# Nesting the branches between the units of an attention, instead of placing them one behind the other

**Profile.** The page is one execution under the profiler, slowest core; times in us unless marked ns, Lnnn a source line. Parts: engine busy times, 40 slices in busy tenths (PEclk is TensorE's granted clock), DMA queues, the critical chain, the costliest instruction groups (busy, mean ns, idle before and its releaser), DMA issues. The chain is left out here.

```text
span 3210.7 us, 48004 instructions
## 1 busy us (share of the span) xinstructions
PE 2925.7 (91%) x18048; PEld 1172.8 (37%) x18048; DVE 1481.2 (46%) x3536; ACT 2332.2 (73%) x2586; POOL 214.9 (7%) x193
## 2 busy tenths in 40 slices
PE   1998998999999999999999999489999999999986
PEld 0221221222222222222222222266666666666654
DVE  6221220322441333232421311668888888866574
ACT  2999999999999999999999999223343334333332
POOL 0000000000000000000000000111111111111110
PEclk9999999999999999999999999699999999999998
DMA  3411111311211221111210110221122111111010
GB/s 115 141 41 36 59 39 36 101 37 35 89 37 35 83 68 42 57 42 43 69 55 28 45 42 21 81 66 53 53 78 66 59 59 59 46 56 50 26 47 21
DMA packets 125601, 177.69 MB, mean 55 GB/s; under 512 B 42248, under 2 KB 100616, under 8 KB 125128
## 3 DMA queue, kind: packets, MB, share of 16 engines
q1 hardware_dynamic: 122392, 172.53, 16.7%
q10 hardware_dynamic: 2992, 2.23, 0.2%
HBM read 107.62 MB, written 67.11 MB: 54 GB/s over the span
## 5 line engine op out<-in xcount | busy, mean ns | idle before, releaser
L717 ACT ACTIVATE probs<-ps 128x1024 f32<-128x1024 f32 x2048 | 1894.4, 1173 | 87.0 <-PE ps L456 83.6
L585 PE MATMUL ps<-probs,vals 128*32 128x512 f32 x8192 | 1094.2, 607 | 0.0
L456 PE MATMUL ps<-qT,kT 64*128 64x512 f16 x4096 | 730.3, 387 | 109.8 <-DMA kT<-split_dram 28.1
L456 PEld LDWEIGHTS ps<-qT,kT 64*128 64x128 f16 x4096 | 173.5, 93 | 1152.0 <-ACT probs L717 1025.3
L872 DVE COPY sums<-ps 128x512 f32<-128x512 f32 x64 | 44.3, 692 | 502.3 <-PE ps L585 502.3
L585 PEld LDWEIGHTS ps<-probs,vals 128*32 128x32 f32 x8192 | 162.0, 108 | 294.2 <-issue 232.8
L1310 PE MATMUL layers_ps<-yT,weight_mem 128*128 128x512 f32 x512 | 227.6, 595 | 11.2 <-ACT hT L1551 10.0
L1316 PE MATMUL layers_ps<-weight_mem,hT 128*128 128x256 f32 x1024 | 231.5, 380 | 0.0
L1578 ACT ACTIVATE gate<-layers_ps 128x512 f32<-128x512 f32 x96 | 57.3, 597 | 224.9 <-PE layers_ps L1464 224.8
L1316 PEld LDWEIGHTS layers_ps<-weight_mem,hT 128*128 128x128 f32 x1024 | 193.0, 190 | 29.8
L1464 PE MATMUL layers_ps<-n4T,weight_mem 128*128 128x512 f16 x768 | 176.7, 384 | 7.3 <-DVE n4T L1801 7.3
(11 more groups left out here) (224 smaller groups left out, 2607.6 us busy)
## 6 DMA issues: line engine op xcount, KB each, us to landing
split_dram<-parts SPq DMA_DIRECT2D x28, 768.0 KB, 3.7
qT<-split_dram SPq DMA_DIRECT2D x126, 128.0 KB
kT<-split_dram SPq DMA_DIRECT2D x126, 128.0 KB
heads_dram<-result SPq DMA_DIRECT2D x64, 128.0 KB, 7.4
q_in<-q_dram SPq DMA_DIRECT2D x16, 512.0 KB, 3.3
n_in<-n_dram SPq DMA_DIRECT2D x16, 512.0 KB, 3.4
x_in<-x_dram SPq DMA_DIRECT2D x16, 512.0 KB, 5.2
out_dram<-y_out SPq DMA_DIRECT2D x16, 512.0 KB, 4.3
```

The costliest lines, as they stand in the source:

```text
L456: last = nc.tensor.matmul(SCORES[slot][:, n * BANK:(n + 1) * BANK], kT[buf][rows, j * P:(j + 1) * P], qT[buf][rows, q0:q0 + BANK], start=T ...
L585: mm = nc.tensor.matmul(ACC[32 * c:32 * c + 32, :], vals[buf][:, j, :], probs[:, j % PROBS, c * BANK:(c + 1) * BANK], start=(j == 0), stop ...
L717: nc.scalar.activation(probs[:, j % PROBS, half * T // 2:(half + 1) * T // 2], SCORES[slot_of(at)], ACT.Exp, scale=OPERAND_SCALE ** -2).th ...
```

**Old kernel.**

- median of 3 runs: 3211.97 us
- profiled execution, its span: 3210.7 us
- PE (TensorE) busy: 2925.7 us, 91%
- ACT (ScalarE) busy: 2332.2 us, 73%
- DVE (VectorE) busy: 1481.2 us, 46%
- POOL (GpSimd) busy: 214.9 us, 7%
- exponentials (L717), first and last start: 68.7 and 2006.8 us
- DMA, instruction queues q8 and q14: 2.29 and 0.63 MB

**Computes.**

```python
def _L0_attn_ref(inputs, rotation_params, entangle_params):
    B, T, _ = inputs.shape                                   # 4, 2048, 256
    x = inputs.reshape(B, T, 16, 16).transpose(0, 2, 1, 3)
    q = x * rotation_params[None, :, None, :]
    k = x * entangle_params[None, :, None, :]
    v = x
    attn_scores = jnp.einsum('bhid,bhjd->bhij', q, k) * 0.25
    attn_weights = jax.nn.softmax(attn_scores, axis=-1)
    out = jnp.einsum('bhij,bhjd->bhid', attn_weights, v)
    return out.transpose(0, 2, 1, 3).reshape(B, T, EMBED_DIM)

x = L0_attn_inputs                                           # (4, 2048, 256)
x = x + _layernorm(_L0_attn_ref(_layernorm(x, axis=-1), rotation_params, entangle_params), axis=-1)
x = x + _layernorm(_L0_ffn_ref(_layernorm(x, axis=-1), ...), axis=-1)
x = x + _layernorm(_L1_attn_ref(_layernorm(x, axis=-1), ...), axis=-1)
x = x + _layernorm(_L1_ffn_ref(_layernorm(x, axis=-1), ...), axis=-1)
```

**Change tried.** Each unit's branch now tests for the safe case, and the flag is computed the other way round. The later units stand inside the safe branch of the earlier one, on TensorE and on VectorE. The Else part of unit i holds all units from i on with maxima, and the last half head.

```diff
-            for i, unit in enumerate(UNITS):
+            def units_from(i):
+
                 pe.wait_ge(flags_ready, i + 1)
                 pe.sem_inc(waited, 1)
-                is_general = pe.value_load(flags[0:1, i:i + 1], min_val=0, max_val=1)
-                with pe.If(is_general > 0):
-                    unit_of_heads(unit, True)
+                is_safe = pe.value_load(flags[0:1, i:i + 1], min_val=0, max_val=1)
+                with pe.If(is_safe > 0):
+                    unit_of_heads(UNITS[i], False)
+                    if i + 1 < len(UNITS):
+                        units_from(i + 1)
+                    else:
+                        second_half(NHD - 1, False)
                 with pe.Else():
-                    unit_of_heads(unit, False)
-            second_half(NHD - 1, False)
+                    for unit in UNITS[i:]:
+                        unit_of_heads(unit, True)
+                    second_half(NHD - 1, False)
+
+            units_from(0)
...
-                    ch.link(V.tensor_scalar(flags[:, unit:unit + 1], widest[:, 1, :], SAFE, None, ALU.is_gt))
+                    ch.link(V.tensor_scalar(flags[:, unit:unit + 1], widest[:, 1, :], SAFE, None, ALU.is_le))
...
-            for i, unit in enumerate(UNITS):
-                is_general = dve.value_load(flags[0:1, i:i + 1], min_val=0, max_val=1)
+            def units_from(i):
+
+                is_safe = dve.value_load(flags[0:1, i:i + 1], min_val=0, max_val=1)
                 steps_done = fch.n
-                with dve.If(is_general > 0):
-                    unit_of_heads(unit, True)
+                with dve.If(is_safe > 0):
+                    unit_of_heads(UNITS[i], False)
+                    if i + 1 < len(UNITS):
+                        units_from(i + 1)
+                    else:
+                        second_half(NHD - 1, False)
                 fch.n = steps_done
                 with dve.Else():
-                    unit_of_heads(unit, False)
-            second_half(NHD - 1, False)
+                    for unit in UNITS[i:]:
+                        unit_of_heads(unit, True)
+                    second_half(NHD - 1, False)
+
+            units_from(0)
             dve.wait_ge(weights_ready, 3)
```

**After the run.** Run time went down by 0.53%.

The changed kernel takes 3195.47 us (median of 5 runs, 3194.22 to 3196.79) against 3211.97 us for the kernel before: a ratio of 0.9947, with a 95% interval of 0.9935 to 0.996.

A forecast was written before the change was run, and what follows sets the result against it. The prediction took ScalarE's exponentials to bound attention. From 3212 us it took off 12.6 us at the entries and added 8.8 us for the exits: 3208 us, with 8 times in 10 between 3199 and 3215.

The forecast's parts named there:

- The gain at the entries: At four later unit entries in attention, ScalarE's whole loss of 3.16 us each goes: 12.6 us less.
- the three score slots ahead: In attention, score slots ahead cover TensorE gaps; a branch whose first side is taken, 0.88 us, is less than they cover.
- The exit: At attention's end, TensorE and VectorE leave five nested branches by successive jumps, 2.2 us each: 11 less 2.2, 8.8 us back.
- The 2.2 us hidden: Between VectorE's last work (2011.54) and the next block's start (2013.77), 2.2 us of the exit jumps are hidden.
- the other case: At attention's end, five exit jumps stay separate, giving 3208 us; joined into one, the time would be near 3200.
- The first entry: At the first unit's entry in attention, the gap hides behind the first operands' DMA; no gain was counted there.
- The way to the slower side: At attention's end, five exits cost 4.1 us each, 20.5 less 2.2: 18.3 us back, 3218 us; slower had chance 0.13.
- That no unit uses maxima: In attention, no group of heads needs maxima; scores run exactly 4096 times, so the wide Else parts aren't entered.

**Why the prediction was wrong.**

**The main cause.** On TensorE, a taken jump over the part with maxima holds the sequencer for 3.3 to 3.9 us, and one that falls through for under 0.1 us. The changed kernel takes four such jumps out of the middle of TensorE's stream. The gaps before the scores at the entries of later units, 16.3 us together, vanished, and ScalarE, the bound engine, waited 21.4 us instead of 34.3 us behind its first exponential. With TensorE's part of the change alone the kernel took 3194.12 us, ratio 0.9947, the same as the whole change; with VectorE's part alone it took 3211.99 us, ratio 0.9997. With the sides swapped but the units one behind the other, so that a taken jump comes at the end of every unit, it took 3215.34 us, which is nothing gained.

**The gain at the entries: right in its mechanism, and close in size partly by luck.** The prediction took ScalarE's two gaps at the end of unit 0 (2.44 and 0.72 us), four times, as 12.6 us, and assumed that the three score slots ahead would cover what remains of a branch. ScalarE's waits fell by 12.9 us, and the stretch from the first exponential to the issue of the last store by 13.6 us. The slots hide a part of each jump, so the 16.3 us that TensorE stood still was not the gain; ScalarE's idle time was. But each entry had three gaps and not two, 16.0 us over the four entries (3.75, 3.53, 3.82 and 4.88 us), and 3.0 us of gaps remained there in the changed kernel. The two omissions nearly cancel.

**The clock, which the prediction left out.** Of those 16.0 us, 10.3 us are the gaps right behind the jumps. The other 5.7 us are the second and third gap of each entry, in or just behind a stretch in which TensorE ran at 1.2 GHz instead of 2.4 GHz. It had stood still for 3.8 to 4.3 us, its granted clock had fallen by the time it resumed, and it stayed low for 3.4 us in all (6.8 us at the fourth entry). How much of the 5.7 us the clock alone costs wasn't isolated. One pair of profiles comes near it: at the fourth entry the changed kernel's clock fell without a jump, the eight matmuls of the values took 1.87 us instead of 1.06 us, and ScalarE lost 0.46 and 1.40 us. With the nested form on TensorE and the old one on VectorE the clock stayed at 2.4 GHz there, behind nearly the same TensorE work, and ScalarE lost 0.38 us. What a jump costs is thus more than the gap right behind it.

**The exit: wrong, the step that failed.** The prediction charged five nested exits of 2.2 us, one behind the other, less 2.2 us hidden: 8.8 us given back. The changed kernel makes one exit jump on each engine, because all five ends coincide. The way from the last store's issue to the second block grew from 2.20 to 2.92 us: 0.7 us given back. Without flag loads and branches, both engines' general path left out, it is 2.20 us again. TensorE's jump lasts 3.3 us but begins at 1994.4 us, before VectorE's last result (1995.35 to 1995.77 us); with TensorE's exit alone the way is 2.51 us. VectorE's jump begins later, with its last result, and its next record comes 2.9 us after; with VectorE's exit alone the way is 2.89 us, nearly all of it. So the count was wrong, five for one, and the size was low, 2.2 us against 2.9 us on VectorE and 3.3 us on TensorE. The 2.2 us hidden were right: 2.9 less 2.2 is the 0.7 us. The count of five was one that nothing in the profile showed. The prediction itself said that the time would be near 3200 us if the jumps were joined into one, but it was centred on the other case. Corrected, the sum is 3212 - 12.9 + 0.7 = 3200 us.

**The first entry: wrong by about 2 us.** The prediction said that the first entry hides behind the operands' DMA. The first exponential starts at 68.70 us before and 66.55 us after. It isn't VectorE: with its old branches, its first operand work at 59.44 us instead of 56.68, the first exponential came at 66.45 us. In the profiles of the six kernels measured, the start goes with TensorE's first branch. Where it is taken, the first scores start at 67.99 and 68.97 us; where it falls through or is left out, at 65.04, 65.31, 65.73 and 65.83 us. In the kernel before, TensorE's own jump ends at 60.3 us, long before, and the wait that ends last is that for the operands' DMA. There too, two instruction packets of 16 KB for TensorE and two of 8 KB for VectorE run between 57 and 63 us, when those operands are loaded; the changed kernel has none there. With VectorE's old branches alone, its two 8 KB packets run there as well, and the start is not late. That TensorE's fetches delay the operands in the DMA engines fits these numbers; it is argued from them and wasn't isolated. The operands' first DMA is also issued at moments that differ by up to 2.2 us (55.90 to 58.05 us), but counted from that issue the scores start after 10.9 and 11.3 us where the branch is taken and after 7.8 to 9.1 us where it isn't.

**The rest.** Unrounded, the corrected sum is 3199.8 us; less 2.15 us for the first entry it is 3197.6 us, against 3195.5 us measured. Of the remaining 2.1 us, the profiles show 0.65 us in the second block, which the change doesn't touch, and 0.7 us between the first exponential and the last store beyond ScalarE's idle time. The last 0.8 us is the difference between the profiled executions (15.7 us apart) and the medians (16.5 us apart). The runs of one kernel differ by 2 to 3 us, so this stays unexplained.

**The way to the slower side** was an exit that costs five times a whole entry, 3218 us. It rested on the same count of five and fell with it. That no unit uses maxima was right: the number of score matmuls is the same.

**What to carry to other kernels.**

Put the side of a branch that runs directly behind it, and place its end so that the jump over the other side comes last, where another engine's tail hides it. Swapping the sides alone moves the jump from the entry to the exit and gains nothing. Price a branch by the idle time of the engine that bounds the stage, all of its gaps until the stream runs as before (here three behind each jump, with TensorE's clock lowered in between), and look at the branch records of each sequencer and at the count of jumps in the built program before charging any.

**What the runs showed of the hardware.**

- A taken jump and one that falls through differ by a factor of 50 on TensorE (3.3 to 3.9 us against 0.07 us), and it makes no difference whether the jump has a condition: with the units swapped but not nested, the unconditional exits lasted 3.4 to 4.3 us.
- When TensorE resumed after a gap of 3.8 to 4.3 us in a busy stream, its granted clock stood at 0.50 (1.2 GHz), at all four later entries of the kernel before. It was that low for 3.4 us at three of them and for 6.8 us at the fourth. Eight matmuls of the values then took 1.90 us instead of 1.07 us.
- The flag load itself is short: the same line's register load has a median of 0.32 us in the kernel before and after.

  ```profile
  L654 PEldq TENSOR_LOAD <-flags x5: 302/317/887, 55.3 to 1501.9; - x5
  ```

- VectorE's branch records don't show the stall: all are 0.06 to 0.07 us long in the kernel before, and still its next work starts 3.1 us after the first one (56.34 to 59.48 us), against 0.3 us in the changed kernel (56.34 to 56.68 us). Where an engine's branch looks cheap, read the start of what follows it.
